# Moving the gate's products and a group of transposes to other PSUM banks in a transformer layer

**Profiler page.** One profiled execution on the slowest core, in us unless ns is written; L12 is line 12 of the kernel. 1 busy time (PEld: TensorE's weight loads), 2 busy tenths in 40 slices (PEclk: granted clock), 3 DMA queues, 4 the chain that ended last, 5 costly groups with the idle time before them and its releaser, 6 DMA issues.

```text
span 1523.2 us, 21198 instructions; the slowest of 8 cores (1516.8 to 1523.2 us)
## 1 busy us (share of the span) xinstructions
PE 1344.2 (88%) x7883; PEld 650.7 (43%) x7883; DVE 563.7 (37%) x895; ACT 350.3 (23%) x646; POOL 225.5 (15%) x193
## 2 busy tenths in 40 slices
PE   2267895689988999999999999999999999999993
PEld 1134473244445444444444444444444444444441
DVE  5647804687764000023123033032132032142187
ACT  4547623444552211100100100100100100100132
POOL 1022402043331200000000000000000000000067
PEclk9999977699976999999999999999999999999997
DMA  9978305922301991920921912912913804801167
GB/s 237 271 196 248 128 3 141 143 87 81 112 37 37 171 168 21 168 51 13 168 41 24 170 29 35 160 28 46 156 20 56 152 15 66 142 14 28 35 214 235
DMA packets 45523, 157.90 MB, mean 104 GB/s; under 512 B 5360, under 2 KB 16240, under 8 KB 38000
## 3 DMA queue, kind: packets, MB, share of 16 engines
q0 software_dynamic: 31696, 86.72, 35.3%
q1 hardware_dynamic: 13728, 69.83, 13.5%
HBM read 226.48 MB, written 16.78 MB: 160 GB/s over the span
## 4 chain that ended last, share of the span: by engine, by line
PE 76%; DMA 8%; DVE 6%; issue 5%; ACT 4%; POOL 0%; DVEq 0%; POOLq 0%; ACTq 0%; SPq 0%
PE PSA L841 27%; PE PSA L826 25%; PE PSA L568 7%; PE PSA L592 5%; DMA arena<-wu 4%; PE PSA L524 3%; DMA arena<-xb 3%; DMA arena<-wq 2%; PE PSA L649 1%; PE PSA L517 1%; PE PSA L744 1%; PE PSA L557 1%; PE PSA L585 1%; PE PSA L779 1%; DVE arena L1002 1%
## 5 line engine op out<-in xcount | busy, mean ns | idle before, releaser
L841 PE MATMUL PSA<-arena 128*128 128x512 bf16 x2048 | 444.9, 379 | 6.1 <-DVE arena L1034 4.8
L826 PE MATMUL PSA<-arena 128*128 128x512 bf16 x2048 | 444.3, 379 | 2.7 <-DMA arena<-wu 1.3
L841 PEld LDWEIGHTS PSA<-arena 128*128 128x128 bf16 x2048 | 200.1, 98 | 249.7 <-issue 10.8
L826 PEld LDWEIGHTS PSA<-arena 128*128 128x128 bf16 x2048 | 199.9, 98 | 245.9 <-issue 5.9
L1045 DVE TENSOR_TENSOR arena<-PSA,arena 128x512 f32<-128x512 f32 x256 | 176.7, 690 | 231.1 <-PE PSA L841 230.9
L1245 ACT ACTIVATE arena<-PSA 128x1024 bf16<-128x1024 f32 x64 | 65.5, 1024 | 772.7 <-PE PSA L826 772.7
L1034 DVE TENSOR_TENSOR arena<-arena 128x1024 bf16<-128x1024 bf16 x64 | 44.3, 692 | 501.3 <-ACT arena L1245 501.3
L592 PE MATMUL PSA<-arena 128*128 128x512 bf16 x384 | 102.0, 393 | 18.5 <-DMA arena<-wq 15.3
L568 PE MATMUL PSA<-arena 128*128 128x512 bf16 x512 | 111.3, 379 | 0.8 <-ACT arena L1111 0.8
L493 POOL DMA_DIRECT2D arena<-wu x59 | 31.4, 533 | 432.3 <-PE PSA L826 432.3
L854 DVE BATCH_NORM_STATS2 stat<-arena 128x6 f32<-128x512 f32 x128 | 78.9, 679 | 26.6 <-DMA arena<-xb 26.2
(11 more groups left out here) (129 smaller groups left out, 982.1 us busy)
## 6 DMA issues: line engine op xcount, KB each, us to landing
arena<-xb SPq DMA_DIRECT2D x40, 1024.0 KB, 10.3
arena<-wu POOLq DMA_DIRECT2D x64, 512.0 KB, 12.5
arena<-wd POOLq DMA_DIRECT2D x8, 4096.0 KB, 30.8
arena<-we POOLq DMA_DIRECT2D x4, 2048.0 KB, 24.9
x1sp<-arena SPq DMA_DIRECT2D x8, 1024.0 KB, 4.2
arena<-x1sp SPq DMA_DIRECT2D x8, 1024.0 KB, 8.4
out<-arena SPq DMA_DIRECT2D x14, 512.0 KB, 4.8
arena<-wq POOLq DMA_DIRECT2D x8, 512.0 KB, 15.3
```

The costliest lines, as they stand in the source:

```text
L826: op = e.matmul(pv(512 * pb, 512), wub[m % NWU][:, k, :], xn2Tv[:, k, 512 * seg:512 * (seg + 1)], start=(k == 0), stop=(k == KD - 1))
L841: op = e.matmul(pv(512 * (4 + c), 512), hv[:, k, 128 * tt:128 * (tt + 1)], wdb[g % 2][:, k, 512 * c:512 * (c + 1)], start=(k == 0), stop=( ...
```

**Timings so far.**

- median of the timed runs: 1526.87 us (lowest 1523.66)
- profiled execution: 1524.78 us, span 1523.2 us
- busy over the span: TensorE 88%, VectorE 37%, ScalarE 23%, GpSimd 15%
- chain that ended last: TensorE 76%, DMA 8%, VectorE 6%, ScalarE 4%
- 295 to 375 us: TensorE busy 72.64, VectorE 65.32, ScalarE 35.61 us; granted clock 0.94
- 375 to 478 us: TensorE busy 90.01, VectorE 65.80, ScalarE 55.98 us; granted clock 0.79
- granted clock in 4 us behind the six gates of the stage that wait: 340:344 0.66, 360:364 0.50, 384:388 1.00, 408:412 0.50, 436:440 0.72, 460:464 0.50

**Computes.**

```python
x = x + attn(layernorm(x))      # 16 heads, 4 kv heads; 3072 early keys pooled to 48, 1024 local keys
x = x + ffn(layernorm(x))

def ffn(h):
    logits = h @ gate_w                          # 2048 -> 8
    scale = top_k(logits, 2).values.sum(-1)      # the sum of the two largest
    y = square(relu(h @ up_w)) @ down_w + (h @ expert_weight) * scale
    return layernorm(y) * gamma + beta
```

**Change tried.** The gate of tile tt moves from the end of step 4 tt + 10 to step 4 tt + 11, behind the scores and the first two groups of transposes of probabilities and ahead of the output projection. Its result goes to bank 5, beside the value products, instead of bank 7; the value products of that step wait until VectorE has read it. The transposes into bank 7 no longer wait for that reading. The gate of the seventh tile comes behind the last step. From head 26 on, the first transposes of which come after the last output projection in bank 6, the three groups of a head's transposes have banks 3, 4 and 6, and each waits for the copy of the head before.

```diff
+        NLATE = 4 * NSIDE - 2
+        wbank = lambda n, g: (3, 4, 6)[g] if n >= NLATE else 3 + (wgb[n] + g) % 2
+        gcol = lambda tt: 2560 + 128 if tt < NSIDE - 1 else 3584
...
 def gate(tt):
-                        e.matmul(pv(3584, 8), xn2Tv[:, k, 128 * tt:128 * (tt + 1)], w_[:, k, :],
+                        e.matmul(pv(gcol(tt), 8), xn2Tv[:, k, 128 * tt:128 * (tt + 1)], w_[:, k, :],
...
 def probability_transposes(n, g):
-                G = wgb[n] + g
-                if g >= 2:
+                if n >= NLATE and g == 2:
+                    if n > NLATE:
+                        wait_wide_group(e, n - 1, 2)
+                    else:
+                        e.wait_ge(s_x1, 4 * NSIDE)
+                elif n > NLATE:
+                    wait_wide_group(e, n - 1, g)
+                elif g >= 2:
                     wait_wide_group(e, n, g - 2)
...
-                    op = e.matmul(pv(512 * (3 + G % 2) + 128 * i, 128, 0, wrows(n, kt)),
+                    op = e.matmul(pv(512 * wbank(n, g) + 128 * i, 128, 0, wrows(n, kt)),
...
 for a in range(NWS):          # TensorE, the steps
...
+                gt, gs = side(a, 11)
+                if gs == 0:
+                    e.wait_ge(s_wov, a - 3)
+                    gate(gt)
                 tt, seg = side(a, 0)        # output projection
...
-                    if st >= 1 and g0 == 2:
-                        e.wait_ge(s_top, st)
                     norm_transposes(st, g0, 7)
...
+                    if gs == 0:
+                        e.wait_ge(s_top, gt + 1)
                     for kt in range(wloc(n) + 1):   # value products, bank 5
...
-                tt, seg = side(a, 10)
-                if seg == 0:
-                    if tt + 1 < NSIDE:
-                        e.wait_ge(s_gt, 8 * tt + 10)
-                    gate(tt)
+            gate(NSIDE - 1)
...
 def top_two(tt):              # VectorE
-                e.max(col(TOP, 8), pv(3584, 8)).then_inc(s_top)
+                e.max(col(TOP, 8), pv(gcol(tt), 8)).then_inc(s_top)
```

More of the change, by code:

```diff
@@ L540, in gate @@
                     for w_ in (wghv, wglv):
-                        e.matmul(pv(3584, 8), xn2Tv[:, k, 128 * tt:128 * (tt + 1)], w_[:, k, :],
+                        e.matmul(pv(gcol(tt), 8), xn2Tv[:, k, 128 * tt:128 * (tt + 1)], w_[:, k, :],
                                  start=(k == 0 and w_ is wghv), stop=False)
                 for k in range(KD):
-                    op = e.matmul(pv(3584, 8), xloT[:, k, :], wghv[:, k, :], start=False, stop=(k == KD - 1))
+                    op = e.matmul(pv(gcol(tt), 8), xloT[:, k, :], wghv[:, k, :], start=False, stop=(k == KD - 1))
                 op.then_inc(s_gl)
@@ L1001, in vector_program @@
                         e.wait_ge(s_wv, n - 2)
-                    e.tensor_copy(PTs[n % 3][:, 0:512], pv(512 * (3 + wgb[n] % 2), 512)).then_inc(s_wtd)
+                    e.tensor_copy(PTs[n % 3][:, 0:512], pv(512 * wbank(n, 0), 512)).then_inc(s_wtd)
                 tt, seg = side(a, 11)
@@ L1101, in probabilities_out @@
                 e.copy(out=PTs[n % 3][0:rows, 128 * kt0:128 * (kt0 + cnt)],
-                       in_=pv(512 * (3 + G % 2), 128 * cnt, 0, rows)).then_inc(s_wta)
+                       in_=pv(512 * wbank(n, g), 128 * cnt, 0, rows)).then_inc(s_wta)
             def expert_out(c, tt):
```

**Effect.** Faster: a run takes 1.3% less time than it did.

The changed kernel takes 1504.96 us (median of 6 runs, 1503.68 to 1520.46), the kernel before in the same comparison 1532.4 us. Runs in which the cores of one die had a lower clock than the others are left out of the ratio, so it is not the quotient of these medians: 0.9873, 95% interval 0.9846 to 0.9900, or about 19.4 us of 1526.87. The span of the profiled core went from 1523.2 to 1502.1 us. As a share of the kernel this is small; the stage of the wide heads became a tenth shorter.

The account below looks back on a forecast made before the run. The prediction took TensorE's own work to bound the wide heads' stage, beside a nearly equally long loop through VectorE and ScalarE. It summed 5.6 + 6 + 2.5, about 14 us off 1526.87, to 1512 us, range 1500 to 1523.

Parts of the forecast that it names:

- The wait, 5.6 us for six gates: Six gates wait for ScalarE to empty bank 7; in its own bank, behind covering work, the gate saves all 5.6 us.
- The clock, 6 us: Clock falls behind the gates, estimated at 9 us; most vanish with two chances in three, so 6 us credited.
- The reason given: At the gates, TensorE's wait also seems to cost clock: the step behind one took 2.86 us more, at granted clock 0.50.
- The bank: At the gate, its own bank, with work covering the earlier copy, leaves it nothing to wait for: 5.6 us go.
- The late heads' banks, 2.5 us: Late heads' waits for VectorE's copy make 6.6 us; only 2.5 us of it credited.
- The caution: Late heads: without VectorE's wait, transposes into bank 7 meet ScalarE's exponential and copy, so not all 6.6 us credited.
- The sixth gate: Last of the six gates whose 5.6 us of waits go; the clock estimate says one gate runs at half clock already.
- The way to a slower end: Clock falls at the new place too, and value products sharing bank 5 wait for VectorE, stretching gated steps: 1531 us.

**Why the prediction was right, and where its sum was short.**

The prediction said 1512 us, 14 us off, with a range of 1500 to 1523; the kernel takes 1505 us, by the ratio 19.4 us off. Direction and mechanism hold; three terms were too small.

**The main cause** is TensorE's clock behind the gates. Before, a gate waited 0.93 us for ScalarE's copy of bank 7, and behind 34 of 40 such waits (five gates on eight cores) the granted clock fell to half for some microseconds. With five matmuls of no use put into the wait, the gate left where it was, nearly all the falls vanished, and the 18 steps that hold the five gates went from 108.4 to 99.8 us: 8.6 us by the clock alone, with no time saved by the wait itself. The change removes the wait and the falls together and brings the same steps to 94.2 us.

**The wait, 5.6 us for six gates: right.** With the gate at its old place but in a bank that ScalarE doesn't have to empty, the one gate of the five behind which most cores had seen no fall went from 12.47 to 11.56 us for its two steps: 0.91 us, the wait's 0.93.

**The clock, 6 us: the term that was too small.** The prediction estimated the falls at 9 us and took two thirds of that, as the chance that they vanish at the new place. They vanished nearly all, and the filled wait puts them at 8.6 us. The reason given, that the wait costs clock, holds, but a fall doesn't need the wait: with the wait gone and the gate still between transposes and scores, 13 of 40 gates are followed by one. Two things each take nearly all of them away: dense matmuls ahead of the gate at its old place (2 of 40), or the gate's new place with the output projection right behind it (3 of 40).

**A gain that the prediction didn't have** is the place itself. Where no fall comes, the gate behind the scores costs 0.15 to 0.29 us less for its two steps than at the end of the step without its wait (third gate: 11.27 against 11.56 us). Over five gates that is an estimate of 1 us. TensorE's idle time in these steps hardly differs (0.48 against 0.55 us at the third gate, core 7), so most of it is busy time; why stays open.

**The bank, which the prediction gave as a reason, wasn't one for the first five gates.** At the new place with the gate in bank 7 as before, the 18 steps take 94.2 us too: the scores ahead of the gate cover ScalarE's copy, the output projection behind it covers VectorE's reading.

**The late heads' banks, 2.5 us: too small, because the term set one wait against another and left the clock out.** Alone, with the gate at its old place in bank 7, they made the kernel 0.23% faster (about 3.5 us), and the part of the stage from the 29th head's scores to the last output projection 3.8 us shorter; on top of the gate's move they took 4.4 us off it. The caution was right: the 6.6 us of waits for VectorE's copy went, but the waits for ScalarE ahead of the transposes into bank 7 rose from 5.9 to 10.8 us in the stage. In the changed kernel three of the late steps show it; ahead of the first, ScalarE has the exponential (L1229) and only then the copy of bank 7 (L1105):

```profile
429.41 1.19 ACT L1229 ACTIVATE arena<-arena,stat 128x1072 bf16<-128x1072 f32 x1 [0.39 <-DVE arena L1007]
...
430.74 0.58 ACT L1105 CAST misc<-PSA 128x512 bf16<-128x512 f32 x1
...
431.46 0.38 PE L523 MATMUL PSA<-identb,arena 128*128 128x128 bf16 x4 [1.95 <-ACT misc L1105]
...
436.80 0.38 PE L523 MATMUL PSA<-identb,arena 128*128 128x128 bf16 x4 [0.83 <-ACT misc L1105]
...
441.90 0.38 PE L523 MATMUL PSA<-identb,arena 128*128 128x128 bf16 x4 [1.95 <-ACT arena L1105]
```

TensorE doesn't wait ahead of the third group of transposes any more, but then stands 1 to 2 us ahead of the transposes into bank 7. What the term lacked is the clock: with the same instructions, TensorE's busy time in this part fell on core 7 by 2.05 us with the new banks alone and by 3.48 us on top of the gate's move, at a granted clock of 0.63 in place of 0.58 and of 0.71 in place of 0.60. That is half and three quarters of what the banks brought there. No run changed the clock of this part by itself.

**The sixth gate and the steps behind it, credited with its wait of 0.93 us only.** With the gate moved and the late heads' banks as before, the part from the 29th head's scores to the last output projection goes from 36.5 to 33.8 us, 2.7 us. On core 7 it is 2.11 us of idle and 0.49 us of busy time: besides the gate's wait, one of six waits for VectorE's copy went (6.6 to 5.4 us in all). So here it is mostly waits; the part runs largely at half clock before and after this move (granted clock 0.58 and 0.60).

**The way to a slower end** (the clock falls at the new place as well, and the value products wait for VectorE to read the gate from their bank) didn't come: the value products show no such wait in the list of waits, and the clock fell behind three gates of 40.

The sum of the measured parts is 8.6 (clock) + 4.6 (five waits) + 1.0 (place) + 2.7 (sixth gate and behind) + 4.4 (late banks on top of it) = 21.3 us in the stage, against 19.4 timed. With 0.5 and 3.5 us of the last two by the clock, an estimate of 12 to 13 us of the whole is TensorE's clock. The 1.9 us between 21.3 and 19.4 are within the interval of the ratio (some 4 us to either side); in the profiled core the weights of the last quarter of the expert products came 3.18 us late, where before there was a wait of 0.84 us for ScalarE, but the other cores differ among themselves as much, so the cause stays open.

**What to carry to other kernels.**

A wait of a microsecond on TensorE can cost more behind it than it lasts (here 8.6 us behind five waits of 0.93 us): look at the granted clock and at the lengths of the next equal instructions, not only at the idle column. To price that, fill the wait with useless matmuls and leave all else; if the kernel gets faster, the clock was the loss. Put small matmuls that depend on another engine's copy behind work that covers the copy and directly ahead of dense matmuls; another bank may then not be needed. When one wait is traded for another, compare TensorE's busy time as well: here the same instructions in less busy time went with a higher granted clock.

**What the runs showed of the hardware.**

- The granted clock fell to half (from 2.4 to 1.2 GHz; two score matmuls took 1.03 us instead of 0.60) after only 0.93 us of idle time, followed by 48 matmuls of 8 columns, in an otherwise busy stretch. The Trainium skill (TensorE: Matmul & The Clock Gate, section "A second HAM failure mode: psum-queue depth-cycling") describes a kernel whose TensorE idles briefly between groups of matmuls, often enough that its clock swings between the two levels. The trace agrees that short pauses can do it, with 0.93 us and 34 falls of 40, though here a pause comes only once in four steps, 20 us or more apart.
- Which gate is followed by a fall isn't the same on all cores running the same program. Before, the two steps of the third gate took 12.47 to 12.48 us on six cores and 15.08 and 15.21 us on the two others. In the changed kernel the first two gates take 10.25 and 10.47 us on seven cores and 11.93 and 11.99 us on the profiled one, which had come through its first ten steps 0.1 to 0.4 us faster than the others. One core's profile alone would have misled here; the eight cores of one run are eight samples.
- The 48 small products take about the same time at either clock: 1.30 us behind the fourth gate's wait at 406.60, 1.36 us at half clock at the sixth gate (459.15 to 460.51).
